# Down biases' product in bf16 pieces, two more tiles weighted on TensorE, normalised tokens added behind the loop

**Trace summary.** One profiled execution on the slowest core, in us unless ns is written; L12 is line 12 of the kernel. 1 busy time (PEld: TensorE's weight loads), 2 busy tenths in 40 slices (PEclk: granted clock), 3 DMA queues, 4 the chain that ended last, 5 costly groups with the idle time before them and its releaser, 6 DMA issues.

```text
span 118.0 us, 2506 instructions
## 1 busy us (share of the span) xinstructions
PE 110.3 (93%) x700; PEld 89.4 (76%) x700; DVE 73.9 (63%) x285; ACT 60.1 (51%) x166; POOL 59.7 (51%) x88
## 2 busy tenths in 40 slices
PE   6998998999899999999999999999999999999960
PEld 6996786876665544479999999999999997777740
DVE  0745968887867414248664554979799883028942
ACT  0413357557651648246666666666776665303410
POOL 7344072477778875002666666766766666500000
PEclk9999999999999999999999999999999999999999
DMA  2999999789997223389999999986110000058962
GB/s 69 286 329 248 204 201 222 199 248 334 347 338 261 72 94 142 103 246 250 311 329 322 291 319 281 256 284 182 50 40 9 0 0 0 1 158 269 328 229 89
DMA packets 24411, 23.42 MB, mean 198 GB/s; under 512 B 3217, under 2 KB 21837, under 8 KB 24398
## 3 DMA queue, kind: packets, MB, share of 16 engines
q1 hardware_dynamic: 20462, 16.83, 51.0%
q0 software_dynamic: 2256, 4.34, 9.9%
q10 hardware_dynamic: 1680, 2.10, 5.2%
HBM read 15.64 MB, written 9.57 MB: 214 GB/s over the span
## 4 chain that ended last, share of the span: by engine, by line
PE 72%; DMA 13%; DVE 4%; ACT 3%; SPq 3%; issue 2%; POOL 1%; DVEq 1%; POOLq 0%
PE bank L745 12%; PE bank L765 12%; PE bank L755 12%; DMA slots_flat<-results_dram 6%; PE bank L603 6%; PE bank L610 6%; PE bank L728 6%; DMA xs<-in_x_dram 5%; PE bank L522 3%; PE bank L533 3%; PE bank L563 2%; PE bank L542 2%; DMA results_dram<-r_out,dest 2%; PE bank L794 2%; SPq L317 2%
## 5 line engine op out<-in xcount | busy, mean ns | idle before, releaser
L494 POOL DMA_INDIRECT results_dram<-r_out,dest x31 | 31.3, 1011 | 24.7 <-DVE dest L1283 14.0
L447 POOL DMA_INDIRECT slots_dram<-rows,slot x16 | 16.0, 999 | 6.8 <-issue 5.9
L937 ACT COPY r_out<-bank 128x256 f32<-128x256 f32 x31 | 11.5, 372 | 15.2 <-PE bank L765 15.2
L921 ACT COPY slots_t<-bank 128x256 f32<-128x256 f32 x31 | 11.5, 376 | 1.5 <-PE bank L728 1.5
L1274 DVE COPY w_now<-weights 128x770 f32 x15 | 11.1, 740 | 0.9 <-PE bank L765 0.4
L728 PE MATMUL bank<-ident,slots_flat 128*128 128x128 f32 x62 | 11.6, 272 | 0.0
L728 PEld LDWEIGHTS bank<-ident,slots_flat 128*128 128x128 f32 x62 | 8.6, 141 | 3.4 <-issue 0.3
L1263 DVE SCALAR_TENSOR_TENSOR r_yt<-bank,weights,r_gated 128x128 f32<-128x128 f32 x16 | 5.6, 350 | 7.4 <-PE bank L755 7.4
L745 PE MATMUL bank<-slots_t,weights 128*128 128x128 f32 x64 | 9.9, 277 | 0.2 <-ACT slots_t L921 0.2
L618 PE MATMUL bank<-zeros 128*128 128x128 f32 x50 | 8.9, 331 | 1.1 <-DVE zeros L1058 1.1
L755 PE MATMUL bank<-slots_t,weights 128*128 128x128 f32 x64 | 9.8, 275 | 0.0
(11 more groups left out here) (150 smaller groups left out, 230.3 us busy)
## 6 DMA issues: line engine op xcount, KB each, us to landing
slots_flat<-slots_dram SPq DMA_DIRECT2D x31, 136.0 KB, 3.2
slots_dram<-empty SPq DMA_DIRECT2D x1, 2176.0 KB, 12.9
weights<-in_L_ffn_rg_dram SPq DMA_DIRECT2D x16, 128.0 KB, 3.7
weights<-in_L_ffn_rw_dram SPq DMA_DIRECT2D x16, 128.0 KB, 3.9
weights<-in_L_ffn_rw_dram SPq DMA_DIRECT2D x8, 256.0 KB, 4.5
slots_flat<-results_dram SPq DMA_DIRECT2D x4, 256.0 KB, 6.0
slots_flat<-results_dram ACTq DMA_DIRECT2D x4, 256.0 KB, 6.3
out_dram<-acc SPq DMA_DIRECT2D x8, 128.0 KB, 2.3
```

The source lines that it names most:

```text
L447: pool.indirect_dma_start(out=slots_dram[:, :], out_offset=bass.IndirectOffsetOnAxis(ap=slot[:, t, k:k + 1], axis=0), in_=rows[:, t, :], i ...
L494: pool.indirect_dma_start(out=results_dram[:, :], out_offset=bass.IndirectOffsetOnAxis(ap=dest[:, c:c + 1], axis=0), in_=r_out[:, c % OUT_ ...
L921: act.copy(slots_t[:, c % 2, :, :].rearrange("p k s -> p (k s)"), bank[SLOT_BANK[c % 2]][:, 0:D]).then_inc(slots_copied, 1)
L937: act.copy(r_out[:, c % OUT_RING, :], bank[R_DOWN_BANK[c % 2]][:, 0:D]).then_inc(r_out_copied, 1)
```

**Old kernel.**

- time, median of 3 runs: 119.51 us (119.46 to 119.99)
- time of the profiled execution: 119.73 us
- its span: 118.0 us
- TensorE (PE) busy: 110.3 us, 93%
- VectorE (DVE) busy: 73.9 us, 63%
- ScalarE (ACT) busy: 60.1 us, 51%
- GpSimd (POOL) busy: 59.7 us, 51%
- granted TensorE clock: 1.0
- largest parts of the chain that ended last: PE 72%, DMA 13%, DVE 4%

**Computes.**

```python
def _experts_all(x, g, gb, w1, b1, w2, b2):
    y = gelu(einsum('bsd,edf->bsef', x, g) + gb, approximate=False)
    y = y * (einsum('bsd,edf->bsef', x, w1) + b1)
    return einsum('bsef,efd->bsed', y, w2) + b2

def ffn(x, ...):                       # x: 8 x 128 tokens of 256, 16 routed experts, 2 shared, 2 chosen
    aff = sigmoid(einsum('bsd,de->bse', x, wa))
    topk_p, topk_i = top_k(aff, 2)
    topk_p = topk_p / sum(topk_p, axis=-1, keepdims=True)
    combine = sum(one_hot(topk_i, 16) * topk_p[..., None], axis=2)
    routed = einsum('bsed,bse->bsd', _experts_all(x, rg, rgb, rw1, rb1, rw2, rb2), combine)
    shared = sum(_experts_all(x, sg, sgb, sw1, sb1, sw2, sb2), axis=2)
    return x + shared + routed

x = x + xattn(layernorm(x), ctx, mask)   # softmax attention over 128 memory tokens
x = x + ffn(layernorm(x), ...)
```

**Change tried.** The float32 shares (`combine`) and the down biases (`b2_rows`) are each split into three bf16 pieces that add up to them. The nine products of pieces are stacked: 4 blocks of 18 rows and 5 blocks of 18 rows, so that two bf16 products replace one float32 product per tile. VectorE splits the shares in steps 11 to 13 of the loop, GpSimd splits the biases ahead of its first scatter of results, and SyncE copies the nine bias pieces to their rows with nine transfers, placed before it reads the row numbers of the extra tiles. The turning of the shares is done in two halves, the first in the loop's last pass. TensorE makes the shared products of four tiles at a time, and weights tiles 2, 3, 4 and 7 where it weighted 6 and 7. VectorE adds the normalised tokens behind the loop where it did so in steps 8 to 15, reads its registers in step 9 where that was step 12, and takes the tiles of the tail in another order, as the stores do.

```diff
-    WEIGHTED = 2
+    WEIGHTED = (2, 3, 4, 7)
+    ADDED = (0, 1, 5, 6)
+
+    SUMMED = (0, 1, 5, 6, 2, 3, 4, 7)
+    FINISHED = (0, 1, 5, 2, 3, 6, 4, 7)
+
+    SUM_PAIRS = ((0, 1), (2, 3), (4, 7), (5, 6))
+
+    PIECES = 3
+    FIRST_BLOCKS = 4
+    BLOCKS = (FIRST_BLOCKS, PIECES * PIECES - FIRST_BLOCKS)
...
-        combine_t = sb("combine_t", [EA, N])
-        share_diag = sb("share_diag", [P, WEIGHTED, K, P])
+        combine_rest = sb("combine_rest", [P, PIECES - 1, T, EA])
+        combine_pieces = sb("combine_pieces", [P, T, PIECES * PIECES, EA], BF16)
+        combine_t = sb("combine_t", [BLOCKS[1] * EA, 2, T, P], BF16)
+        share_diag = sb("share_diag", [P, len(WEIGHTED), K, P])
...
+            sp.wait_ge(b2_piece_made, 2 * PIECES - 1)
+            for m in range(PIECES * PIECES):
+                half, o = m // FIRST_BLOCKS > 0, m if m < FIRST_BLOCKS else m - FIRST_BLOCKS
+                sp.dma_start(b2_blocks[o * EA:(o + 1) * EA, int(half), :],
+                             b2_pieces[:, m % PIECES, :]).then_inc(b2_blocks_in, 16)
+
             sp.wait_ge(extras_made, 2)
             first_row = loaded(SP, extra_row[0:1, :], (E - 1) * N + N - P)
...
-                    sp.wait_ge(second_added, t + 1)
+            for t in FINISHED:
+                if t in ADDED:
+                    sp.wait_ge(second_added, ADDED.index(t) + 1)
                 else:
-                    sp.wait_ge(down_added, t + 1)
+                    sp.wait_ge(down_added, SUMMED.index(t) + 1)
...
+            pool.tensor_copy(ident_b[:, :], ident[:, :]).then_inc(ident_b_made, 1)
+            pool.wait_ge(small_in, 32)
+            pool.tensor_copy(b2_pieces[:, 0, :], b2_rows[:, :]).then_inc(b2_piece_made, 1)
+            pool.wait_ge(b2_piece_made, 1)
+            pool.tensor_tensor(b2_rest[:, 0, :], b2_rows[:, :], b2_pieces[:, 0, :], ALU.subtract).then_inc(b2_piece_made, 1)
+            pool.wait_ge(b2_piece_made, 2)
+            pool.tensor_copy(b2_pieces[:, 1, :], b2_rest[:, 0, :]).then_inc(b2_piece_made, 1)
+            pool.wait_ge(b2_piece_made, 3)
+            pool.tensor_tensor(b2_rest[:, 1, :], b2_rest[:, 0, :], b2_pieces[:, 1, :], ALU.subtract).then_inc(b2_piece_made, 1)
+            pool.wait_ge(b2_piece_made, 4)
+            pool.tensor_copy(b2_pieces[:, 2, :], b2_rest[:, 1, :]).then_inc(b2_piece_made, 1)
 
             for c in range(NT):
...
+            def turn_combine(q):
+                for t in range(q * T // 2, (q + 1) * T // 2):
+                    for half, o in enumerate((0, FIRST_BLOCKS)):
+                        rows_of = BLOCKS[half] * EA
+                        at = half * HALF + t % (T // 2) * P
+                        mm = pe.transpose(bank[COMBINE_BANK[q]][:, :].bitcast(BF16)[0:rows_of, at:at + P],
+                                          combine_pieces[:, t, o:o + BLOCKS[half], :].rearrange("p m e -> p (m e)"),
+                                          ident_b[:, :])
+                mm.then_inc(combine_turned, 1)
+
             for s in range(NT + LAST_LAG):
                 if s < NT:
                     turn_slots(s)
                 if 1 <= s < NT + 1:
                     routed_gate(s - 1)
                     routed_up(s - 1)
+                if s == NT + 1:
+
+                    pe.wait_ge(combine_piece_made, 2 * PIECES - 1)
+                    pe.wait_ge(ident_b_made, 1)
+                    pe.wait_ge(slots_copied, NT - 1)
+                    turn_combine(0)
                 if s >= LAST_LAG:
                     routed_down(s - LAST_LAG)
 
             def down_place(t):
-                return bank[DOWN_BANK[t // 2]][:, (t % 2) * D:(t % 2 + 1) * D]
+                pair = [t in p for p in SUM_PAIRS].index(True)
+                second = SUM_PAIRS[pair].index(t)
+                return bank[DOWN_BANK[pair]][:, second * D:(second + 1) * D]
 
             def shared_down(t):
                 for e in range(SH):
                     pe.matmul(down_place(t), y_t[:, e, t * P:(t + 1) * P], wd[:, e, :],
-                              start=(e == 0 and t % 2 == 0), stop=False, skip_group_check=True)
+                              start=(e == 0 and t in [p[0] for p in SUM_PAIRS]), stop=False, skip_group_check=True)
 
             def shared_bias(t):
-                mm = pe.matmul(down_place(t), combine_t[:, t * P:(t + 1) * P], b2_rows[:, :],
-                               start=False, stop=True, skip_group_check=True)
-                if t % 2 and t < T - WEIGHTED:
+                for half in range(2):
+                    mm = pe.matmul(down_place(t), combine_t[0:BLOCKS[half] * EA, half, t, :],
+                                   b2_blocks[0:BLOCKS[half] * EA, half, :], start=False, stop=True, skip_group_check=True)
+                if t in (1, 6):
                     mm.then_inc(shared_made, 1)
 
             def weigh_results(t):
                 pe.wait_ge(picked_in[t], 16)
                 for k in range(K):
-                    mm = pe.matmul(down_place(t), share_diag[:, t - (T - WEIGHTED), k, :], picked[:, t, k, :],
+                    mm = pe.matmul(down_place(t), share_diag[:, WEIGHTED.index(t), k, :], picked[:, t, k, :],
                                    start=False, stop=True, skip_group_check=True)
-                if t % 2:
+                if t in (3, 7):
                     mm.then_inc(weighted_made, 1)
 
-            pe.wait_ge(combine_made, 1)
             pe.wait_ge(slots_copied, NT)
             pe.wait_ge(r_yt_made, NT)
             pe.wait_ge(r_gelu_made, NT)
-            for t in range(T):
-                mm = pe.transpose(bank[COMBINE_BANK[t // 4]][0:EA, (t % 4) * P:(t % 4 + 1) * P], combine[:, t, :],
-                                  ident[:, :])
-            mm.then_inc(combine_turned, 1)
-            shared_down(0)
-            shared_down(1)
-            pe.wait_ge(small_in, 32)
+            turn_combine(1)
+            for t in (0, 1, 2, 3):
+                shared_down(t)
+            pe.wait_ge(b2_blocks_in, 16 * PIECES * PIECES)
             pe.wait_ge(combine_copied, 2)
-            shared_bias(0)
-            shared_bias(1)
-            for t in range(2, T, 2):
+            for t in (0, 1, 2, 3):
+                shared_bias(t)
+            for t in (5, 6, 4, 7):
                 shared_down(t)
-                shared_down(t + 1)
+            pe.wait_ge(combine_copied, 4)
+            for t in (5, 6, 4, 7):
                 shared_bias(t)
-                shared_bias(t + 1)
-            pe.wait_ge(diag_made, WEIGHTED * K)
-            for t in range(T - WEIGHTED, T):
+            pe.wait_ge(diag_made, len(WEIGHTED) * K)
+            for t in WEIGHTED:
                 weigh_results(t)
...
-            act.wait_ge(combine_turned, 1)
             for q in range(2):
-                act.copy(combine_t[:, q * HALF:(q + 1) * HALF],
-                         bank[COMBINE_BANK[q]][0:EA, :]).then_inc(combine_copied, 1)
+                act.wait_ge(combine_turned, q + 1)
+                for half, blocks in enumerate(BLOCKS):
+                    act.copy(combine_t[0:blocks * EA, half, q * T // 2:(q + 1) * T // 2, :].rearrange("r t s -> r (t s)"),
+                             bank[COMBINE_BANK[q]][:, :].bitcast(BF16)[0:blocks * EA, half * HALF:(half + 1) * HALF]
+                             ).then_inc(combine_copied, 1)
...
-            for t in range(T - WEIGHTED):
+            for t in ADDED:
                 scale_second(t)
...
+            def split_combine(i):
+
+                left = combine[:, :, :] if i == 0 else combine_rest[:, i - 1, :, :]
+                dve.wait_ge(combine_made, 1)
+                dve.wait_ge(combine_ones_made, 1)
+                if i:
+                    dve.wait_ge(combine_piece_made, 2 * i)
+                dve.tensor_copy(combine_pieces[:, :, PIECES * i:PIECES * (i + 1), :],
+                                left.rearrange("p t (o e) -> p t o e", o=1).broadcast_to([P, T, PIECES, EA])
+                                ).then_inc(combine_piece_made, 1)
+                if i < PIECES - 1:
+                    dve.wait_ge(combine_piece_made, 2 * i + 1)
+                    dve.tensor_tensor(combine_rest[:, i, :, :], left, combine_pieces[:, :, PIECES * i, :],
+                                      ALU.subtract).then_inc(combine_piece_made, 1)
 
             def multiply(c):
                 dve.wait_ge(r_up_made, c + 1)
@@ -1303,44 +1373,50 @@
                 multiply(c)
                 if c < 7:
                     tables(c)
-                elif c <= 12:
+                elif c <= 11:
                     gates(c)
-                if c == 12:
+                if c == 9:
                     dve.wait_ge(extras_made, 2)
                     expert = loaded(DVE, extra_expert[0:1, :], E - 1)
                 if 0 <= c + 2 - E < XT:
                     copy_weights(c + 2 - E)
-                if 8 <= c < 16:
-                    add_hn(c - 8)
+                if 11 <= c < 11 + PIECES:
+                    split_combine(c - 11)
```

(87 more changed lines are left out.)

**After the run.** New time over old: 1.050, so slower.

The changed kernel took 125.85 us in the median (124.66 to 129.2), the kernel before 120.02 us beside it (118.83 to 121.92). The ratio is 1.050, with a 95% interval of 1.045 to 1.055: slower by 5%. Executions that the chip disturbed are left out of every ratio, and where too few others remained no ratio is given. Both kernels scatter by 1 to 2% between executions, so small steps are read from landmarks inside the traces.

A forecast was written before the change was run, and what follows sets the result against it. TensorE was taken to bound the kernel in loop and tail. From 119.5 us, minus 1.0 us for the shorter tail, plus 2.3 us for the new wait in the loop, came 120.8 us, range 118.5 to 122.2 us.

The forecast's parts named there:

- The direction: Whole kernel: slower by over 0.5% at chance 0.7, within 0.5% at 0.1, faster by over 0.5% at 0.2.
- the path of the loss: Loop: nine more SyncE issues ahead of the extra tiles' reads make TensorE stand for those rows, 2.3 us in the middle.
- the price of an issue: SyncE's queue: 0.33 to 0.47 us per small transfer plus some 0.04 us between, 3.3 to 4.6 us for nine.
- The sum: Extra tiles' rows in the loop: with nine issues ahead of their reads, they land at 75.5 to 77.5 us.
- the stop: Loop, first extra tile: TensorE stands for 1.3 to 3.3 us, nothing of it comes back; 2.3 us in the middle.
- The spare time: Loop, first extra tile: rows land about 72.9 us, TensorE turned them at 74.18 us, so 1.3 us to spare.
- The tail: After the loop: TensorE ends about 1.5 us earlier, but picked results and VectorE's sums hold the end; 1.0 us counted.
- The bias products: Tail: one bf16 pass replaces two float32 instructions, so bias work falls from about 4.2 us to an estimated 1.8 us.
- VectorE's sums for the tiles that TensorE does not weight: Tail: VectorE's sums for tile 6, with the last picked results, hold the end, so 1.0 us of 1.5 us counts.
- The normalised tokens: Behind the loop: VectorE's adding of them costs nothing, as VectorE waits there.

**Why the prediction was wrong.**

It said 120.8 us (118.5 to 122.2), 1.3 us slower; measured were 125.85 us beside 120.02, 5.8 us slower. The direction was right, and so was the path of the loss: nine more issues delay a read, and TensorE stops for its rows. The size was not: the issues were priced too low, and the lower clock behind the stop was left out.

**The main cause.** The change puts nine small transfers, which copy the bias pieces to their rows, on SyncE ahead of its reads of the extra tiles' rows. Issuing them takes 6.8 us, so the first of those reads went out at 76.08 us instead of 69.97, and TensorE, which works in order, stood 3.9 us and then ran about 3 us at 1.2 GHz. With the nine moved behind those reads and the rest left as it was, the kernel took 0.9975 of the time before (0.991 to 1.004) instead of 1.050.

**The failed step: the price of an issue.** The prediction sized the nine issues at 3.3 to 4.6 us, 0.33 to 0.47 us each, from issues of other transfers (a bias load of 16 rows at 0.47 us, a 128-row read at 0.33). They took 0.70 us each and 6.8 us together, 2.2 to 3.5 us more. The price came from loads from DRAM with other row counts, where these are copies of 18 rows inside the on-chip memory. With 16 rows in place of 18 an issue took 0.59 us, so the row count is part of it. The sum had a slip beside that: 3.3 us of issues on a first read at 69.97 us and 2.9 us to land give 76.2 us, not 75.5, and so a stop of 2.0 to 3.3 us instead of 1.3 to 3.3. TensorE stood 3.9 us, where the forecast had 2.3.

**The missing term: the clock.** The prediction priced the stop by its length alone. After 3.88 us without work the step took 3.03 us instead of 1.55, 1.5 us more. With the 1.6 us by which the stop was longer than forecast that makes 3.1 of the 4.5 us that the forecast fell short. With 17 products of zeros laid into the wait the step took 1.61 us. After waits of 2.6 us (16-row transfers) and 1.4 us (four transfers ahead, five behind) the clock stayed at 1.00 in the profiled executions. All twelve executions of the changed kernel had a mean clock of 0.960 to 0.986; of 30 executions of the kernel before 23 had 0.996 or more, and of 22 with all nine or five of the nine moved behind the reads all had 0.993 or more. The link is not tight: with the zeros, and with 16-row transfers, two of four executions still had 0.986 or less, and no trace of them was kept.

**The spare time.** The prediction gave the reads 1.3 us to spare, and let only the rest of the delay through. That held in kind: with four of the nine issues ahead (3.10 us) the kernel took 1.002 of before (0.998 to 1.006), not four ninths of 5%. In the changed kernel the first read came 6.1 us later, 5.7 us against TensorE's loop, which itself was 0.4 us later, and TensorE waited 3.9 us: 1.8 us were absorbed, more than 1.3, as that read landed 2.4 us after its issue, where 2.9 was counted. In the run with four ahead, the weights went out late and 1.4 us of wait remained.

**The tail.** Forecast was 1.0 us less. The bias products shrank as said, to 0.89 us for four tiles (1.78 us for eight; the estimate was 1.8 us, before 4.2). But TensorE had nothing to win by it alone: in all traces it ends on the last picked results. From the first picked read to the end the profiled executions took 14.4 us before, and 14.8 us where only the nine transfers were added to the kernel before; the five of kernels with the new tail took 12.3 to 13.4 us. Against before that is 1.0 to 2.1 us less. What is argued, not isolated, is its share-out: the picked results land sooner, 8.0 us after their first issue where it was 9.3 us, as fewer stores of finished tiles run beside them, and only one tile's weighting of 1.13 us follows the last landing, where it was 1.98 us for two. VectorE's sums for the tiles that TensorE does not weight hold the end, as forecast: the chain that ended last runs through ScalarE and VectorE there, where before it ran through TensorE's weighting. In the median of the whole kernel little of it shows (0.9975, that is 0.3 us less, with an interval from 1.1 us less to 0.5 us more). Part was given back in the loop, by VectorE's earlier reading of its registers: the pass of TensorE behind it lasted 1.72 us in the changed kernel and 2.18 us with the transfers moved, where 1.55 is usual; before, the reading three steps later cost 0.11 us (a pass of 1.66 us). The prediction did not have this term. Another part went between the last scatter's issue and the first picked read, 2.27 us before and 2.31 to 3.64 us in the five traces with the new tail: from that issue to the end it is 16.7 us before, and 15.4 to 17.0 us in the five.

**The normalised tokens** behind the loop cost nothing, as forecast: the eight sums ran from 104.76 to 107.54 us, and VectorE then still waited 2.71 us for TensorE's first biases.

**What to carry to other kernels.**

An in-order queue of issues is a resource with a price of its own: before putting small transfers on it, add up their issue times and hold the sum against the spare time of the next transfer that someone waits for. Put what is needed only at the end behind what the loop needs next; moving these nine lines took the whole 5% back. Price a stop of TensorE by its length and by what the clock does behind it, and take an issue's price from a transfer of the same shape and the same memories.

**What the runs showed of the hardware.**

A transfer of 18 rows of 512 B takes longer to issue than one of 16 (0.70 us and 0.59 us), and also than the read of 128 rows of 1,088 B (0.33 us): the bytes do not set it. The issues of that read before, and of the nine in the changed kernel (columns: duration ns min/median/max, first and last start):

```profile
L388 SPq DMA_DIRECT2D slots_flat<-slots_dram x15: 332/333/361, 70.0 to 81.0; - x15
L405 SPq DMA_DIRECT2D b_blocks<-b_pieces x9: 697/697/864, 67.0 to 73.1; - x9
```

The packets of SyncE's queue tell the two shapes apart (before, changed kernel, 16 rows; columns: packets, MB, share):

```profile
q1 hardware_dynamic: 20462, 16.83, 51.0%
```

```profile
q1 hardware_dynamic: 20705, 16.91, 48.9%
```

```profile
q1 hardware_dynamic: 20750, 16.90, 49.4%
```

Nine transfers of 18 rows add 243 packets, 27 each, 9 more than rows; nine of 16 rows add 288, 32 each, 16 more than rows. The Trainium skill, page "DMA: Bandwidth & Descriptors", section "Why a DMA increments its semaphore by 16 and not by 1", states that a transfer is spread over the largest number of engines up to 16 that divides its rows, one completion each, and that the issuing sequencer itself adds the missing rest up to 16. The packets agree with 9 and 16 completions. That the adding makes the 0.11 us would fit, but no run isolates it.

The landing of the last scatter varies: from its issue by GpSimd to the first picked read passed 2.27 us before, 4.20 us with only the nine transfers added, and 2.31 to 3.64 us in the five traces with the new tail. It sits on the path that sets the end, so it may be one source of the 1 to 2% between executions; with one trace of each kernel that is an estimate, and whether the new tail lengthens it is open.

Reading 15 numbers into registers stopped VectorE for 1.52 us before, and for 1.58 to 2.42 us in the traces with the reading in step 9. SyncE needed 1.99 us for it in the changed kernel.
